# A bfloat16 part by a second subtraction from PSUM, and expert results in rows by partition

**Profiler page.** How to read it: one execution, slowest core, us unless ns; L and a number is a source line. 1 busy time by engine, 2 the same in 40 slices (tenths; PEclk the granted TensorE clock), 3 DMA queues, 4 the chain that set the end, 5 groups by cost and what they waited for, 6 DMA issues and landing times.

```text
span 1424.0 us, 18613 instructions
## 1 busy us (share of the span) xinstructions
PE 1142.2 (80%) x5634; PEld 642.8 (45%) x5675; DVE 905.8 (64%) x1414; ACT 683.5 (48%) x1190; POOL 595.1 (42%) x334
## 2 busy tenths in 40 slices
PE   6754178788787888788999999999930999999990
PEld 1211033243243333353344444444520999999980
DVE  4888799989989989957666666665140332233325
ACT  2555456546546645714565555566420344343422
POOL 1111698978987988933213022000036111111112
PEclk8888599999998999998999999999965999999995
DMA  5700210200300300056323243110682111111105
GB/s 171 202 1 1 76 62 31 88 16 1 118 0 15 118 0 15 0 165 208 108 88 117 67 146 109 36 46 1 223 309 96 34 37 37 37 37 37 37 23 181
DMA packets 65921, 110.05 MB, mean 77 GB/s; under 512 B 7970, under 2 KB 48866, under 8 KB 63554
## 3 DMA queue, kind: packets, MB, share of 16 engines
q1 hardware_dynamic: 60602, 98.01, 21.1%
q0 software_dynamic: 3408, 9.33, 1.8%
q10 hardware_dynamic: 1856, 2.03, 0.4%
HBM read 80.06 MB, written 31.58 MB: 78 GB/s over the span
## 4 chain that ended last, share of the span: by engine, by line
PE 52%; POOL 14%; issue 12%; DVE 8%; DMA 1%; ACT 1%; ACTq 0%; POOLq 0%; DVEq 0%; SPq 0%
PE bank L1022 10%; POOL arena L1334 9%; PE bank L1033 9%; PE bank L843 5%; PE bank L831 4%; PE bank L856 4%; PE bank L747 4%; PE bank L845 3%; POOL sorted_x L1409 2%; PE bank L814 2%; PE bank L798 2%; DVE arena L1548 2%; DVE arena L1506 2%; PE bank L870 1%; POOL arena L1327 1%
## 5 line engine op out<-in xcount | busy, mean ns | idle before, releaser
L1334 POOL TENSOR_TENSOR arena<-arena 128x1024 f32<-128x1024 f32 x128 | 297.3, 2354 | 2.5 <-POOL arena L1327 2.2
L1506 DVE TENSOR_TENSOR_SCAN arena<-bank,arena 128x1024 f32<-128x1024 f32 x128 | 290.7, 2281 | 9.3 <-ACT bank L1142 8.6
L747 PE MATMUL bank<-arena,cst 128*128 128x512 f32 x512 | 250.6, 624 | 2.3 <-DVE arena L1530 1.9
L1584 DVE CUSTOM_DVE_ANT_0 arena<-bank,arena 128x512 bf16<-128x512 f32 x256 | 174.4, 691 | 113.5 <-PE bank L831 111.3
L1142 ACT ACTIVATE bank<-arena 128x511 f32 (+1 forms) x256 | 166.0, 681 | 145.9 <-DVE arena L1506 145.7
L1190 ACT ACTIVATE arena<-bank 128x512 f32<-128x512 f32 x256 | 152.2, 597 | 140.9 <-PE bank L845 110.4
L1264 ACT ACTIVATE arena<-bank,arena 128x128 f32<-128x128 f32 x312 | 89.1, 369 | 179.1 <-PE bank L1022 179.1
L723 PE MATMUL bank<-arena,onehot 96*128 (+1 forms) x256 | 82.1, 404 | 112.4 <-DVE arena L1548 97.5
L1415 POOL DMA_INDIRECT results<-arena,place_of x39 | 53.7, 1378 | 238.3 <-DVE arena L1775 238.3
L747 PEld LDWEIGHTS bank<-arena,cst 128*128 128x128 f32 x512 | 101.6, 200 | 104.6 <-issue 85.3
L1022 PE MATMUL bank<-arena 128*128 128x128 f32 x1248 | 147.6, 277 | 0.1
(11 more groups left out here) (181 smaller groups left out, 1518.9 us busy)
## 6 DMA issues: line engine op xcount, KB each, us to landing
arena<-b_rows SPq DMA_DIRECT2D x16, 1024.0 KB, 4.7
arena<-in_we SPq DMA_DIRECT2D x16, 1024.0 KB, 12.9
arena<-oper SPq DMA_DIRECT2D x31, 448.0 KB, 4.9
oper<-arena SPq DMA_DIRECT2D x84, 128.0 KB, 1.8
arena<-sorted_x SPq DMA_DIRECT2D x39, 128.5 KB
arena<-in_mask SPq DMA_DIRECT2D x4, 1024.0 KB, 6.2
arena<-in_maskT SPq DMA_DIRECT2D x4, 1024.0 KB, 5.5
arena<-results SPq DMA_DIRECT2D x8, 512.0 KB, 7.5
```

The costliest lines, as they stand in the source:

```text
L747: last = nc.tensor.matmul(ybank, ident, hs[:, u % RH, j, :], start=q == 0 and j == 0, stop=q == NQ - 1 and j == QN - 1)
L1334: nc.gpsimd.tensor_tensor(hs[:, u % RH], dx[:, c % 2:c % 2 + 1, :].broadcast_to([P, QN, L]), Ball[:, q * QN:(q + 1) * QN, :], ALU.mult).th ...
L1506: nc.vector.tensor_tensor_scan(h, banks[:, u % RA * QN * L:(u % RA + 1) * QN * L], h, 0.0, ALU.mult, ALU.add).then_inc(scan_done, 1)
L1584: nc.vector.tensor_tensor_reduce(junk[:, m % 2, :], bank[m % 2][:, :], mq[:, k // G % 2, t, :], -1.0, 3e38, ALU.add, ALU.min, negm[:, k % ...
```

**Starting point.**

| what | before |
|---|---|
| time, median of 3 | 1423.42 us |
| profiled execution | 1425.82 us, span 1424.0 us |
| TensorE busy over the span | 1142.2 us, 80% |
| VectorE busy over the span | 905.8 us, 64% |
| GpSimd busy over the span | 595.1 us, 42% |
| mean granted TensorE clock | 0.917 |
| row maxima L1584, 128x512, 256 times | 691 ns mean; 113.5 us idle before them, 111.3 of it until TensorE |
| subtraction L1575, 16 times | 685 to 693 ns |
| cast L1577, 16 times | 426 ns least, 428 ns median, 4070 ns most |
| mask addends L1355, 3 times | 7082 ns each |
| TensorE idle before a score matmul L831 until VectorE | 2.42 us at 682.26, 1.83 us at 769.91, 1.61 us at 862.81 |
| load of the results L656, 8 transfers of 512 KB | 7.5 us median to landing |

**Reference program.**

```python
def _L0_xattn_ref(query, keys, values, W_q, W_k, W_v, W_o, query_pos, key_pos, mask):
    Q = (query @ W_q.T).reshape(b, q_len, NUM_HEADS, HEAD_DIM).transpose(0, 2, 1, 3)
    K = (keys @ W_k.T).reshape(b, k_len, NUM_HEADS, HEAD_DIM).transpose(0, 2, 1, 3)
    V = (values @ W_v.T).reshape(b, k_len, NUM_HEADS, HEAD_DIM).transpose(0, 2, 1, 3)
    scores = jnp.einsum('bhqd,bhkd->bhqk', Q, K) * scale
    dist = (query_pos[:, :, None] - key_pos[:, None, :]).astype(scores.dtype)
    scores = scores - _slopes(NUM_HEADS)[None, :, None, None] * dist[:, None, :, :]
    scores = jnp.where(mask[:, None, :, :] == 0, -jnp.inf, scores)
    m = jnp.max(scores, axis=-1, keepdims=True)
    e = jnp.exp(scores - m)
    out = jnp.einsum('bhqk,bhkd->bhqd', e / (1.0 + jnp.sum(e, axis=-1, keepdims=True)), V)
    return out.transpose(0, 2, 1, 3).reshape(b, q_len, DIM) @ W_o.T

def _L0_ffn_ref(x, rw1, rb1, rw2, rb2, we1, be1, we2, be2):
    logits = jax.nn.silu(xt @ rw1 + rb1) @ rw2 + rb2
    _, idx = jax.lax.top_k(logits, 2)
    w = jax.nn.softmax(jnp.where(mask, logits, -jnp.inf), axis=1)   # mask: the two chosen
    h = jax.nn.silu(jnp.einsum('nd,edh->enh', xt, we1) + be1[:, None, :])
    eo = jnp.einsum('enh,ehd->end', h, we2) + be2[:, None, :]
    return xt + jnp.einsum('ne,end->nd', w, eo)

x = _layernorm(x + _L0_attn_ref(x, ...))                  # the scan
x = _layernorm(x + _L0_xattn_ref(x, ctx_1024, ctx_1024, ...))
x = _layernorm(x + _L0_ffn_ref(x, ...))
```

**Patch.** The cast that made the second part becomes a subtraction like the first one, of the same two inputs, with the result in bfloat16; the wait between the two on VectorE goes, and the one signal, now `rest2_done` at the second subtraction, releases both GpSimd's third part and the PSUM bank. Apart from that, the row that a token's result takes in DRAM is changed: inside a batch, partition p's four tokens lie in four rows one after the other (row 4p+t in place of 128t+p), so the row numbers of GpSimd's iota and the load's view of the rows change together. The output's view does not change.

```diff
@@ load of the expert results (SyncE)
                     sp.dma_start(yg[:, k, b * TT:(b + 1) * TT, :], results[k * T + b * L:k * T + (b + 1) * L].rearrange(
-                        "(t p) d -> p t d", p=P)).then_inc(gathered[b], 16)
+                        "(p t) d -> p t d", p=P)).then_inc(gathered[b], 16)
@@ third_part (GpSimd)
-                pool.wait_ge(mid2_done, SIDES * DC * b + i + 1)
+                pool.wait_ge(rest2_done, SIDES * DC * b + i + 1)
                 nc.gpsimd.tensor_tensor(split[:, side, 2, c, :], rest2[:, i % 2, :], split[:, side, 1, c, :],
                                         ALU.subtract).then_inc(lo2_done, 1)
@@ ids (GpSimd)
                 t = side * NT // 2
-                nc.gpsimd.iota(x2row[:, t:t + NT // 2, D].bitcast(I32), [[P, NT // 2]], base=k * T + t * P,
-                               channel_multiplier=1).then_inc(id_done, 1)
+                nc.gpsimd.iota(x2row[:, t:t + NT // 2, D].bitcast(I32), [[L, NT // 2 // TT], [1, TT]],
+                               base=k * T + t // TT * L, channel_multiplier=TT).then_inc(id_done, 1)
@@ parts_of (VectorE)
                 dve.wait_ge(hi2_out, SIDES * DC * b + i + 1)
                 past(dve, lo2_done, SIDES * DC * b + i - 1)
-                nc.vector.tensor_tensor(rest2[:, i % 2, :], o, split[:, side, 0, c, :], ALU.subtract).then_inc(rest2_done, 1)
-                dve.wait_ge(rest2_done, SIDES * DC * b + i + 1)
-                nc.vector.tensor_copy(split[:, side, 1, c, :], rest2[:, i % 2, :]).then_inc(mid2_done, 1)
+                nc.vector.tensor_tensor(rest2[:, i % 2, :], o, split[:, side, 0, c, :], ALU.subtract)
+                nc.vector.tensor_tensor(split[:, side, 1, c, :], o, split[:, side, 0, c, :], ALU.subtract).then_inc(rest2_done, 1)
```

More of the change, by code:

```diff
@@ L341, in decoder_kernel @@
             sem(n) for n in ("ld_aw", "ld_pos", "ld_ctx", "ld_mq", "ld_mk", "pos_st"))
-        x1n_done, mq_done, mk_done, neg0, xt_mm, xt_out, kq_mm, hi2_out, rest2_done, mid2_done, lo2_done, v_mm, v_out = (
+        x1n_done, mq_done, mk_done, neg0, xt_mm, xt_out, kq_mm, hi2_out, rest2_done, lo2_done, v_mm, v_out = (
             sem(n) for n in ("x1n_done", "mq_done", "mk_done", "neg0", "xt_mm", "xt_out", "kq_mm", "hi2_out", "rest2_done",
-                             "mid2_done", "lo2_done", "v_mm", "v_out"))
+                             "lo2_done", "v_mm", "v_out"))
         s1_mm, max_done, mrow_st, mrow_done, m_mm, q2_done = (
```

**Effect.** Run time went down by 0.61%.

The changed kernel takes 1415.24 us (median of 7 runs, 1414.11 to 1419.17), the kernel before 1424.89 us (7 runs, 1422.57 to 1427.58) beside it: a ratio of 0.9939 with a 95% interval of 0.9924 to 0.9955, so 6 to 11 us faster. The forecast was 1415.2 us, in a range from 1411.5 to 1418.5. The profiled execution has a span of 1417.4 us for 1424.0 before.

A forecast was written before the change was run, and what follows sets the result against it. The prediction took TensorE to bound the attention, with VectorE having room except at three held casts. It summed 1423.4 - 7.2 (holds) - 1 (earlier first landing) = 1415.2 us, range 1411.5 to 1418.5.

The forecast's parts named there:

- it is the cast which is held, and until GpSimd's operation ends: In attention, once per next batch, VectorE's SBUF-to-SBUF cast is held, ending with GpSimd's 7.08 us mask addends: 4.07 against 428 ns.
- a subtraction from PSUM would not be held: Inside GpSimd's 7.08 us, the subtraction reading PSUM takes its usual 0.69 us, so a second one should not be held.
- about 7.2 us would come back in the attention: TensorE loses 3.8, 1.8 and 1.7 us behind three held casts, 7.3 us on the chain; about 7.2 should return.
- the ordinary gaps: Part of TensorE's 7.3 us lost in the three attention stretches, put at "a tenth or so", that would not come back.
- the longer instruction adds 0.26 us on VectorE each time: Second subtraction in the cast's place, 16 times: 0.69 for 0.43 us, 4 us in all, hidden in VectorE's idle time.
- the rows in DRAM bring the first mix forward by about 1 us: At the kernel's end, transfers with a quarter of the pieces land about 1 us earlier, no more than 2 of 5.6.
- The way to the other side: New subtraction held by GpSimd like the cast, three stalls stay, longer instructions on top: about 1426 us; slower given 0.03.

**Why the prediction was right, and where it was loose.**

The main cause of the gain: in three places, once for each next batch, VectorE's cast from one SBUF tile to another stood still until GpSimd's 7.08 us operation on the mask had ended (4.07, 3.26 and 3.26 us for a usual 0.43). Behind it the row maxima came late, TensorE had no free score bank and waited, up to 2.4 us, and behind one of the three waits it ran a few matmuls at a lower clock (0.86 over 12 us). The subtraction that took the cast's place reads PSUM and takes 0.68 us in all 16 places, and TensorE's waits for the row maxima fell from 8.7 to 3.3 us. The cause is shown from both sides: with the operand from PSUM alone, wait and rows as before, the kernel took 1417.0 us against 1425.9, and with the cast left as it was and only GpSimd's operation cut into four, it took 1417.5 against 1424.1. What is shown is that holds of the cast by GpSimd's one long operation cost this time; by what path the one holds the other, no run here shows. The second and the third hold in the trace of the kernel before:

```profile
761.89 7.08 POOL L1355 TENSOR_SCALAR arena<-arena 128x2048 bf16<-128x2048 int32 x1
...
765.99 3.26 DVE L1577 CAST arena<-arena 128x512 bf16<-128x512 f32 x1
...
854.79 7.08 POOL L1355 TENSOR_SCALAR arena<-arena 128x2048 bf16<-128x2048 int32 x1
...
858.90 3.26 DVE L1577 CAST arena<-arena 128x512 bf16<-128x512 f32 x1
```

- That it is the cast which is held, and until GpSimd's operation ends: right for the operation of this kernel. Each of the three ended 0.28 or 0.29 us after GpSimd did. With GpSimd's work done twice as two operations, the cast got in between them. The Trainium skill (page SBUF — State Buffer, section Who interferes with whom) says that a VectorE operation in a two-port mode, which a cast can enter, is fully blocked by a GpSimd operation that came first, not slowed. The trace of before agrees: 4.07 us, ending 0.28 us after GpSimd's 7.08. The run with GpSimd's work in four pieces of 128x512 does not, and the measurement decides: a cast that started 1.30 us into a piece took its usual 0.43 us, and the piece took 2.19 us for 1.92, so there it was GpSimd that lost time.
- That a subtraction from PSUM would not be held: right, 680 to 683 ns everywhere. It was read from the first subtraction, which had kept its 0.69 us inside the same operation.
- That about 7.2 us would come back in the attention, from TensorE's missing busy time in three stretches of 12 us: right in size. Those stretches went from 9.58 (at a clock of 0.86, so 8.2 at full clock), 10.17 and 10.34 us to 11.94 each, which is 7.1 us; the ordinary gaps in the forecast's 7.3 us are thus 0.2 us, and not the tenth of it that it names. In seven profiled executions the attention up to the first work of routing is 383.9 us on average in the four without long holds and 392.2 in the three with them, 8.2 us apart, and 7.1 without the one kernel whose GpSimd work is doubled. Where the low clock falls was not foreseen: with the rows in DRAM alone, and the casts held as before, it came behind the third wait (0.91 from 860 to 880 us) and not behind the first. The interval in the timed runs is wider: 6 to 11 us for the whole change.
- That the time came out at 1415.24 for a forecast of 1415.2 us is in part luck: the forecast subtracts 8.2 us from 1423.4, while the kernel before took 1424.89 beside the changed one, so the medians fell by 9.7.
- That the longer instruction adds 0.26 us on VectorE each time, 4 us in all, hidden: the step that was mis-sized. Two subtractions with no wait between them start 0.60 us apart, and the next row maximum comes 0.60 behind, while subtraction and cast, with the wait, were 0.72 apart and the next row maximum came 0.35 behind. The pair went from 1.07 to 1.20 us up to the next row maximum, so 0.13 and not 0.26 each, about 2 us in all. It was hidden as forecast (TensorE busy for 11.94 of 12 us in the three stretches), so the sum did not suffer.
- That the rows in DRAM bring the first mix forward by about 1 us: right in kind, 0.8 measured (5.56 to 4.75 us). The load's packets are 4 KB for 1 KB (62,850 in all for 65,921). The timed runs can't resolve it: with the rows alone the ratio is 0.9995, between 0.9981 and 1.0008. So this term of the forecast's sum shows in the trace and not in the times.
- Where the reasoning was narrower than it sounded: it put the remedy down to PSUM. A maximum of two inputs from SBUF (the same tile twice) in the cast's place gave 1416.5 us against 1425.9. It was held, but to a point 5.04 us into GpSimd's 7.08 in all three places, so by 1.3, 0.5 and 0.5 us, and TensorE waited 0.37 us behind the longest of these. The Trainium skill (page SBUF — State Buffer, section Who interferes with whom) says that a VectorE instruction with two SBUF inputs contends with a GpSimd instruction that reads SBUF. The trace agrees that it is held, and differs on how long: not for the whole instruction.
- The way to the other side, that the new subtraction is held as the cast was and the kernel takes about 1426 us, did not come; its price does not follow from its terms either, as 0.26 us more in three places adds 0.8 us to 1423.4.

**What to carry to other kernels.**

Look for an instruction whose longest duration is many times its median (4.07 us for 0.43 here), and see what the neighbour engine was doing when it ended: a mean hides it (16 casts, three of them held, cost about 7 us of 1424). A hold between VectorE and GpSimd can be taken away from either side, by giving VectorE an operand from PSUM though that is slower per instruction (0.68 for 0.43 us), or by cutting GpSimd's operation into pieces (four of 128x512, with casts of 0.43, 0.75 and 0.76 us). It need not go altogether: a hold of 1.3 us cost TensorE 0.37 us. What to count is not the hold but what TensorE lacks behind it, its busy time at its clock in the stretch.

**What the runs showed of the hardware that was not expected.**

A VectorE operation with two SBUF inputs (the same tile twice) ended 5.04 us after the start of GpSimd's 7.08 us operation, three times out of three, while a cast ended only 0.28 us after its end; why the two differ stays open. Between two such operations of GpSimd a held cast gets its turn, and the following one takes 0.05 us longer. In pieces of 128x512 (1922 ns each, 0.8 us more for four than the one of 7082 ns) a cast is not held to the end: one ran at its usual 0.43 us inside a piece, which took 0.27 us longer, and two that started 0.14 and 0.13 us after their piece ended 0.89 us into its 1.92. While the results were loaded, the DMA engines moved 372 to 447 GB/s with packets of 4 KB in the kernel with the rows alone (343 to 439 in the changed one), and 344 to 354 with those of 1 KB, but for 376 to 385 at the start.
